# A deeper head pipeline in a rotary attention stage, and experts' weights loaded in another order

### What does this kernel compute?

```python
def _L0_ffn_ref(hidden_states, gate_weight, gate_up_proj, down_proj, merge_groups, dominant_experts):
    logits = jnp.einsum('th,eh->te', x, gate_weight)
    probs = jax.nn.softmax(logits.astype(jnp.float32), axis=-1).astype(logits.dtype)
    top_val, top_idx = jax.lax.top_k(probs, TOP_K)
    top_val = top_val / jnp.sum(top_val, axis=-1, keepdims=True)
    sel_group = merge_groups[top_idx]
    onehot = jax.nn.one_hot(sel_group, G, dtype=top_val.dtype)
    w_tg = jnp.einsum('tk,tkg->tg', top_val, onehot)
    gu = gate_up_proj[dominant_experts]
    dn = down_proj[dominant_experts]
    h = jnp.einsum('th,goh->tgo', x, gu)
    gate, up = jnp.split(h, 2, axis=-1)
    act = jax.nn.silu(gate) * up
    y = jnp.einsum('tgi,ghi->tgh', act, dn)
    out = jnp.einsum('tg,tgh->th', w_tg, y)
...
def _L1_attn_ref(x, Wq, bq, Wk, bk, Wv, bv, Wo, bo, key_weights):   # 32 heads of 64, 8 key heads
    q = apply_rope(q)
    k = apply_rope(k)
    scores = jnp.einsum('bkgsd,bktd->bkgst', qg, k) * SCALE
    scores = scores * key_weights.reshape(1, NUM_KV, GROUP, 1, 1)
    scores = jnp.where(causal, scores, -jnp.inf)
    a = jax.nn.softmax(scores, axis=-1)
    o = jnp.einsum('bkgst,bktd->bkgsd', a, v)
    return o @ Wo.T + bo
```

### Which lines change?

In the rotary stage the scores run four heads ahead instead of three, the maxima three instead of two and the exponentials two instead of one; the score buffers and the maxima get a fifth slot, and the projection tiles start one slot earlier. In the experts stage the gate/up weights of all eight experts are issued ahead of the down weights, with semaphores of their own for each half of the experts; they are split by halves of the experts instead of by rows of the contraction, routing comes ahead of the first hidden product, and the down weights are split behind the first tile's products.

```diff
+            which = []
             for n in range(GR):
-                x = sp.value_load(dom[0:1, n:n + 1], min_val=0, max_val=E - 1)
+                which.append(sp.value_load(dom[0:1, n:n + 1], min_val=0, max_val=E - 1))
                 sp.dma_start(gu_in[:, :, n * 2 * I:(n + 1) * 2 * I],
-                             one(gate_up, x).rearrange("(c p) o -> p c o", p=P)).then_inc(w_loaded, 16)
+                             one(gate_up, which[n]).rearrange("(c p) o -> p c o", p=P)).then_inc(gu_loaded[n // HALF], 16)
+            for n, x in enumerate(which):
                 first, end = n * I, (n + 1) * I
...
                     sp.dma_start(dn_in[p0:p0 + m, t, :], one(down, x)[first - n * I:first - n * I + m, :])\
-                      .then_inc(w_loaded, 16)
+                      .then_inc(dn_loaded, 16)
...
-            pe.wait_ge(w_loaded, W_ALL)
+            pe.wait_ge(w_loaded, W_SMALL)
             logits(0)
-            pe.wait_ge(w_ready, 3)
-            hidden(0, 0)
             pe.wait_ge(const_ready, 2)
             selected(0)
             weights(0)
+            pe.wait_ge(w_ready, 1)
+            hidden(0, 0)
+            pe.wait_ge(w_ready, 2)
             hidden(0, 1)
...
             turned_x(0)
-            act.wait_ge(w_loaded, W_ALL)
-            for dc in range(DC):
-                act.activation(gu[0][:, dc, :], gu_in[:, dc, :], ACT.Copy, scale=WSCALE).then_inc(w_hi, 1)
-            act.activation(dn[0][:], dn_in[:], ACT.Copy, scale=WSCALE).then_inc(w_hi, 1)
             exps(0)
+            for h, x in enumerate(halves):
+                act.wait_ge(gu_loaded[h], GU_HALF)
+                act.activation(gu[0][:, :, x], gu_in[:, :, x], ACT.Copy, scale=WSCALE).then_inc(w_hi, 1)
             silu(0, 0)
             silu(0, 1)
+            act.wait_ge(dn_loaded, DN_ALL)
+            act.activation(dn[0][:], dn_in[:], ACT.Copy, scale=WSCALE).then_inc(w_hi, 1)
...
-    sc = [s.sb(f"sc{n}", [P, W3]) for n in range(4)]
+    sc = [s.sb(f"sc{n}", [P, W3]) for n in range(5)]
...
-    nm = s.sb("nm", [P, 4, ST])
+    nm = s.sb("nm", [P, 5, ST])
...
-    slot_of = [NH * t // NT - 25 for t in range(NT)]
+    slot_of = [NH * t // NT - 26 for t in range(NT)]
...
                 if 0 <= m < HEADS:
                     turn_probs(m)
-                if 0 <= m + 3 < HEADS:
-                    scores(m + 3)
+                if 0 <= m + 4 < HEADS:
+                    scores(m + 4)
...
-                if 0 <= m + 1 < HEADS:
-                    exp(m + 1)
+                if 0 <= m + 2 < HEADS:
+                    exp(m + 2)
                 if 0 <= m < HEADS:
                     probs_hi(m)
...
                 dve.wait_ge(sc_ps, m + 1)
-                if m >= 4:
-                    dve.wait_ge(t_ps, m - 3)
+                if m >= 5:
+                    dve.wait_ge(t_ps, m - 4)
...
                 if 0 <= m - 1 < HEADS:
                     probs_lo(m - 1)
-                if 0 <= m + 2 < HEADS:
-                    maxima(m + 2)
+                if 0 <= m + 3 < HEADS:
+                    maxima(m + 3)
```

### Where does the old version spend its time?

How to read it: one execution, slowest core, us unless ns; L and a number is a source line. 1 busy time by engine, 2 the same in 40 slices (tenths; PEclk the granted TensorE clock), 3 DMA queues, 4 the chain that set the end, 5 groups by cost and what they waited for, 6 DMA issues and landing times. The chain is left out here.

```text
span 3078.2 us, 64997 instructions
## 1 busy us (share of the span) xinstructions
PE 2829.1 (92%) x21844; PEld 1999.6 (65%) x21844; DVE 2193.1 (71%) x6543; ACT 1832.6 (60%) x4200; POOL 1932.1 (63%) x1844
## 2 busy tenths in 40 slices
PE   7889999999989999989989999959699999978889
PEld 6747757757757757757757757736467667765666
DVE  4567767767767767777767767736488888864656
ACT  6746646646646646646646645636377777765553
POOL 2358768768768767767767767713466666657831
PEclk9899999999999999999999999979899999998999
DMA  4017627627627627627527626540245444536600
GB/s 149 28 31 140 107 49 142 107 49 144 104 50 144 104 47 147 102 51 146 101 48 146 103 49 120 103 132 31 68 82 93 84 89 85 90 71 217 195 30 28
DMA packets 794888, 293.15 MB, mean 95 GB/s; under 512 B 720945, under 2 KB 768569, under 8 KB 794557
## 3 DMA queue, kind: packets, MB, share of 16 engines
q1 hardware_dynamic: 794558, 288.98, 46.4%
HBM read 100.13 MB, written 12.58 MB: 37 GB/s over the span
## 5 line engine op out<-in xcount | busy, mean ns | idle before, releaser
L1042 PE MATMUL ps<-cross_pT_sb,cross_v_sb 128*128 128x256 f16 (+1 forms) x4992 | 701.2, 273 | 4.0 <-DVE cross_pT_sb L1257 4.0
L1144 ACT ACTIVATE cross_sc_sb<-cross_sc_sb,cross_nmx_sb 128x1024 f32<-128x1024 f32 (+1 forms) x512 | 493.7, 964 | 201.3 <-DVE cross_nmx_sb L1282 199.1
L892 POOL TENSOR_TENSOR cross_stage_sb<-cross_sc_sb,cross_stage_sb 128x1024 f16<-128x1024 f32 x256 | 545.4, 2131 | 20.5
L1042 PEld LDWEIGHTS ps<-cross_pT_sb,cross_v_sb 128*128 128x128 f16 (+1 forms) x4992 | 471.8, 98 | 119.2 <-DVE cross_pT_sb L1257 5.1
L1277 DVE CUSTOM_DVE_ANT_0 cross_sc_sb<-ps,cross_mask_sb,cross_nm_sb 128x512 f32<-128x512 f32 (+1 forms) x768 | 451.7, 588 | 59.0 <-PE ps L1004 57.3
L890 POOL CAST cross_stage_sb<-cross_sc_sb 128x1024 f16<-128x1024 f32 x256 | 265.3, 1036 | 344.8 <-ACT cross_sc_sb L1144 344.1
L1257 DVE TENSOR_TENSOR cross_pT_sb<-ps,cross_pT_sb 128x512 f16<-128x512 f32 (+1 forms) x512 | 248.9, 486 | 159.6 <-ACT cross_pT_sb L1127 159.6
L1004 PE MATMUL ps<-cross_kT_lo_sb,cross_qT_hi_sb 128*128 128x512 f16 (+1 forms) x1024 | 343.2, 335 | 0.0
L1004 PE MATMUL ps<-cross_kT_hi_sb,cross_qT_lo_sb 128*128 128x512 f16 (+1 forms) x1024 | 342.1, 334 | 0.0
L1004 PE MATMUL ps<-cross_kT_hi_sb,cross_qT_hi_sb 128*128 128x512 f16 (+1 forms) x1024 | 341.2, 335 | 0.8 <-DVE cross_nm_sb L1277 0.8
L1127 ACT CAST cross_pT_sb<-ps 128x512 f16<-128x512 f32 (+1 forms) x512 | 212.2, 414 | 121.5 <-PE ps L1013 121.2
(11 more groups left out here) (428 smaller groups left out, 7351.9 us busy)
## 6 DMA issues: line engine op xcount, KB each, us to landing
cross_bq_sb<-x_bq SPq DMA_DIRECT2D x64, 256.0 KB, 3.8
memory_c_in_sb<-ctxT SPq DMA_DIRECT2D x8, 1601.0 KB, 7.2
cross_c_in_sb<-ctxT SPq DMA_DIRECT2D x24, 512.0 KB, 5.8
memory_v_in_sb<-ctx SPq DMA_DIRECT2D x8, 1536.0 KB
cross_mask_sb<-mask SPq DMA_DIRECT2D x45, 256.0 KB, 3.1
cross_pT_sb<-cross_stage_sb SPq DMA_TRANSPOSE x512, 3.2
cross_wq_in_sb<-x_wq SPq DMA_DIRECT2D x4, 512.0 KB, 8.8
cross_wo_in_sb<-x_wo SPq DMA_DIRECT2D x4, 512.0 KB, 9.7
```

The source lines that it names most:

```text
L892: pool.tensor_tensor(lo, p, hi, ALU.subtract).then_inc(split_lo, 1)
L1042: last = pe.matmul(ps[:, OB[m % 2], 0:2 * P], v[vv][0:rows[e], e, g * HD:(g + 1) * HD], pT(m % 2, pp, e)[0:rows[e]].rearrange("p g s -> p ...
L1144: act.activation(piece, piece, ACT.Exp, bias=nmx[:, n % 3:n % 3 + 1], scale=-1.0, accum_out=sums[:, n, part:part + 1]).then_inc(exp_done i ...
```

### How fast was the old version?

| | |
|---|---|
| time, median of 3 runs | 3088.36 us (3087.08 to 3092.89) |
| profiled execution: time, span | 3079.99 us, 3078.2 us |
| busy over the span: TensorE, VectorE, ScalarE, GpSimd | 92%, 71%, 60%, 63% |
| first command of the experts stage | 2027.88 us |
| rotary turnings of probabilities, first and last | 2235.3 and 2749.4 us |

### What was expected?

The experts' start was taken as bound by one bundle of weights, the rotary stage by TensorE (237.02 of 250 us busy). 12 + 15 = 27 us, 3088.4 - 27 = 3061 us, between 3048 and 3075.

### Faster or slower?

The kernel now needs 1.1% less time.

The changed kernel takes 3057.02 us (median of 4 runs, 3050.76 to 3060.68) against 3090.01 us before: a ratio of 0.9889, with a 95% interval of 0.9871 to 0.9907. It is faster by 33 us; the forecast was 27 us faster, 3061 us, in a range from 3048 to 3075.

The account below looks back on a forecast made before the run.

Parts of the forecast that it names:

- rotary step: Rotary stage: one more slot between exponential and turning removes most of TensorE's wait for the exponential, 15 of 26.5 us.
- experts step: Start of experts stage: gate/up issued first, in halves, lets first products start 13 to 14 us earlier; 12 us gained.
- the second sequence's rows: Experts stage: these rows, still issued at 2046.26, land near 2048.7 and hold the next turning to about 12 us gain.
- the projection tiles, moved by one slot: Rotary stage, slower case: tiles moved against outputs make VectorE late at more slots, about 3098 us; slower given 0.03.
- the releaser: Rotary stage: what TensorE waits for ahead of the turning is the exponential, 26.5 us in 28 waits.
- the late scores and low parts: Rotary stage: the next score or low part arrives late in places, so only 15 of the 26.5 us are taken.
- VectorE's rotation after projections: Rotary stage: VectorE, at 85%, has 1.5 us of rotation in slots after projections, so not all the wait goes.
- The slot added at the start: Start of rotary stage: the extra slot holds no work of its own; no time was charged for it.

### Why the time was forecast well and the rotary step wrongly

The forecast was 27 us, 12 from the experts' start and 15 from the rotary stage; the traces show 12.5 and 15.0, and the runs 33 (0.9889, from 0.9871 to 0.9907). The two numbers came out, but only one of the two reasons did. That the rotary stage gained just the 15 us is luck: the reason that was given for them, the deeper lags, is worth 4.9 of them by itself.

The experts step held. Before, the first hidden product waited for all weights and all their low parts, 26.93 us into the stage; now it comes at 12.97 us, because gate/up is issued first and is split by halves of the experts. The step said that the halves would gain 13 to 14 us and that the second sequence's rows, issued behind the weights, would hold the gain to 12. In the trace the halves gained 14.0 and 14.6 us, the next turning waited 1.42 us for those rows, and the stage went from 170.4 to 157.9 us. With the experts half of the change alone it took 158.0. With the whole change, but the down weights issued between the gate/up weights again, it took 165.1: the load order is worth 7.2 us of it, some 1.3 of them by a lower clock in that run.

The rotary step is the one that failed: that one more slot between the exponential and the turning of a head's probabilities would bring the 15 us, and that the projection tiles, moved by one slot, would bring nothing, or harm. With the exponential one head ahead again and all else changed, the rotary stage still took 553.3 us against 564.6 before and 549.6 with the whole change. With the changed experts stage and, in the rotary stage, only the tiles one slot earlier, it took 552.5 us; with only the deeper lags (scores, maxima and exponentials one head further ahead), 559.1; with neither, 564.0. The main cause of the rotary gain is the place of the projection tiles. Between the first and the last turning of the stage, which took 513.9 us before, the earlier tiles take off 9.3 us by themselves, the deeper lags 6.1, and both 17.2; on top of the lags the tiles are worth 11.1, and the lags on top of the tiles 7.9.

Why the place counts, the waits show. Before, TensorE waited 27.5 us for the exponential in this stage, 22.8 of them at just three of the 32 heads of a sequence: heads 7, 14 and 19, counted from 0, by 0.54, 1.35 and 1.39 us. Ahead of head 19, for one, ScalarE had a value copy of 0.59 us and a key cast of 1.05 us to make before the exponential, and TensorE, behind a slot of 3.28 us with an output product and a value projection, had two bare slots of 0.97 us and ran dry. With the tiles one slot earlier, the slot with that value projection is followed by one with an output product (1.63 us) and only one bare slot. 0.77 us are left of the 1.39, and the sum of the waits falls to 14.6. With only the output products and the normalisation moved one slot later and the tiles left, the same waits appeared one head later (0.77 and 0.49), 14.4 us in all, and a sequence took 64.7 us instead of 66.6. With only ScalarE's high parts of keys and queries moved one slot later, behind the next exponential, the wait for the exponential fell from 27.5 to 4.7 us: it had been late by what ScalarE did ahead of it. In its place the wait for the low part rose from 2.1 to 12.9.

The step had read the releaser right and its size, too: the deeper lags alone removed all of TensorE's wait for the exponential. What it sized wrongly is what comes behind. It gave the late scores and low parts 11.5 of the 26.5 us; with the deeper lags alone, TensorE's wait for the low part rose from 2.1 to 16.4 us, ahead of heads 14 and 19 again, by 0.74 and 0.86 us. A turning also waits for the low part of the head two before it. At both heads that one stands, in VectorE's order, behind the low part of the values (0.69 us), which waits for ScalarE's value copy. The lead of the exponential leaves this chain as it was: at head 19 only 0.5 of the 1.39 us can go. VectorE's rotation after projections, which the step named as the reason, is not what stands there. So the lags alone took only 9.9 of TensorE's 32.2 us of idle time between the turnings, and its busy time rose by 3.8, for a reason that stays open: 6.1 us were left. With the whole change the low part still holds TensorE for 12.9 us, 8.4 of them at head 12, where VectorE makes the normalisation's statistics ahead of it.

The slot added at the start was taken as free. Between the turnings the change gains 17.2 us and the stage 15.0, so 2.2 us are lost at its two ends: the first turning comes 37.8 us after the stage's start instead of 37.0, and the last normalised row 15.0 us after the last turning instead of 13.7. With the rotary half of the change alone the same code lost 0.4 us there (37.4 and 13.7), so it is not shown that the slot costs this.

What stays open: the traces differ by 25.8 us, the runs by 33. The trace of before is of a shorter execution, 3079.99 us, than any timed run of its kernel here, 3085.83 us or more. The rest of the difference is likely in stages that the change doesn't touch, which scatter by more than that (below); the timed runs by themselves don't show it.

### What carries over to other kernels?

When the waits of a pipelined stage are few and long, find the slots they stand in before deepening the pipeline: three heads of 32 carried 22.8 of 27.5 us, and moving the projections by one slot took off nearly half of them with no buffer added. Ask, too, which condition of the same instruction is met next to last: a deeper lag on one link gains only the distance to the second, here 0.5 of 1.39 us at head 19. And at a stage's start, give each first consumer a semaphore of its own and issue in the order of use: the first product came 14 us earlier for it.

### What did the runs show of the hardware that was not expected?

Stages with identical code scatter more than some of the effects sought. The span less the experts and the rotary stage was 2343.2 us in the trace of before, 2344.9 with the change, and 2359.8 with all of the change but the earlier tiles, the longest of the ten traces; the shortest had 2342.7, with the key cast moved. The rotary stage's time between turnings was 496.7 us in all three traces that have its changed form. So effects of a few microseconds were read from stage lengths, and best between inner marks, not from the totals.

The first products of the experts stage run at TensorE's lower clock, and for how long differs between executions of the same code. In the trace of before the granted clock was 0.50 (1.2 of 2.4 GHz) over the first half's products up to 2057.30, and 1.00 from 2057.60. With the rotary half alone, whose experts stage is the same, it was still 0.50 in the second half's products, 6 to 9 us behind the first one. The columns are the stretch, its length, the busy us of PE, PEld, DVE, ACT and POOL, the granted clock, the transfer engines' share and GB/s; first the kernel before, then the rotary half alone:

```profile
2054.80:2057.30 2.50, 2.49 (x8) 1.19 (x9) 1.27 (x12) 1.75 (x3) 0.00 (x0) 0.50 1.06 401
2057.60:2058.20 0.60, 0.60 (x5) 0.37 (x4) 0.00 (x0) 0.00 (x0) 0.00 (x0) 1.00 1.06 386
```

```profile
2061.30:2064.80 3.50, 3.50 (x12) 1.64 (x13) 1.24 (x12) 1.75 (x3) 0.00 (x0) 0.50 1.05 396
2067.20:2070.00 2.80, 2.80 (x10) 1.32 (x10) 1.17 (x5) 0.00 (x0) 0.00 (x0) 0.50 1.10 348
2071.00:2073.00 2.00, 2.00 (x16) 1.27 (x14) 1.67 (x5) 1.98 (x4) 0.00 (x0) 1.00 0.90 233
```

The experts stage took 173.1 us there against 170.4 in the trace of before. The first product came at the same time in both, 27.0 and 26.9 us into the stage, the second sequence's turning behind the second half's products at 36.3 and 33.6, and TensorE waited for no more than 0.51 us in between in either. So the 2.7 us arise where the clock differs; that the clock makes them up is likely from these rows, but was not tried by itself.
